# The next step's layer norm begun a step ahead, fills in odd slots, two v buffers and three dA buffers

**Trace summary.** The page is one execution under the profiler, slowest core; times in us unless marked ns, Lnnn a source line. Parts: engine busy times, 40 slices in busy tenths (PEclk is TensorE's granted clock), DMA queues, the critical chain, the costliest instruction groups (busy, mean ns, idle before and its releaser), DMA issues.

```text
span 21097.6 us, 191673 instructions
## 1 busy us (share of the span) xinstructions
PE 18408.8 (87%) x45506; PEld 7540.0 (36%) x46368; DVE 20038.9 (95%) x11904; ACT 11624.8 (55%) x12409; POOL 19962.6 (95%) x8174
## 2 busy tenths in 40 slices
PE   8888888888888888888888888888888888888888
PEld 3333333333333333333333333333333333333333
DVE  7999999999999999999999999999999999999999
ACT  5555555555555555555555555555555555555554
POOL 8999999999999999999999999999999999999998
PEclk9999999999999999999999999999999999999999
DMA  5555555555555555555555555555555555555555
GB/s 170 184 186 185 187 179 190 183 184 186 181 186 186 183 187 183 188 181 186 185 186 186 181 189 183 185 186 182 187 184 182 187 184 188 181 186 186 184 186 175
DMA packets 1101818, 3886.20 MB, mean 184 GB/s; under 512 B 147584, under 2 KB 158336, under 8 KB 1100416
## 3 DMA queue, kind: packets, MB, share of 16 engines
q1 hardware_dynamic: 1023616, 3733.38, 50.5%
q0 software_dynamic: 26112, 100.67, 2.7%
q10 hardware_dynamic: 50688, 36.88, 0.7%
HBM read 3744.62 MB, written 134.22 MB: 184 GB/s over the span
## 4 chain that ended last, share of the span: by engine, by line
issue 34%; DVE 20%; PE 19%; POOL 17%; ACT 4%; DMA 4%; DVEq 1%; ACTq 1%; POOLq 0%; SPq 0%
DVE ring L818 13%; PE y L676 11%; POOL ring L356 10%; DVE bv L802 6%; DMA c<-c_rows 4%; PE bv L666 3%; PE bank L694 3%; POOL delta L396 3%; ACT dA L507 2%; POOL parts L386 1%; PE bank L741 1%; DVE w L832 1%; POOL u L404 1%; POOL v L364 1%; POOL dbc L381 1%
## 5 line engine op out<-in xcount | busy, mean ns | idle before, releaser
L356 POOL TENSOR_TENSOR ring<-ring,c 128x1024 f32<-128x1024 f32 x6144 | 14327.9, 2372 | 209.8 <-DVE ring L818 200.8
L676 PE MATMUL y<-ring,ident 128*128 128x512 f32 x24576 | 11798.1, 608 | 620.3 <-POOL ring L356 526.8
L818 DVE TENSOR_TENSOR_SCAN ring<-dA,bv 128x1024 f32<-128x1024 f32 x5376 | 12021.6, 2271 | 100.2
L507 ACT ACTIVATE dA<-delta,a_step 128x1024 f32<-128x1024 f32 x5376 | 6022.4, 1146 | 2834.1 <-DVE ring L818 2238.9
L802 DVE TENSOR_TENSOR bv<-u,bv 128x1024 f32<-128x1024 f32 x5376 | 6332.4, 1214 | 844.7 <-POOL u L404 416.8
L676 PEld LDWEIGHTS y<-ring,ident 128*128 128x128 f32 x24576 | 4759.9, 195 | 4967.1 <-issue 3536.8
L666 PE MATMUL bv<-parts,select 128*128 128x512 bf16 x9890 | 3111.5, 390 | 1915.7 <-DVE ring L818 1856.0
L666 PEld LDWEIGHTS bv<-parts,select 128*128 128x128 bf16 x10752 | 729.5, 99 | 5732.1 <-DVE ring L818 5122.7
L507 ACT ACTIVATE bv<-delta,a_step 128x1024 f32<-128x1024 f32 x768 | 859.5, 1119 | 2426.8 <-DVE ring L818 2289.4
L364 POOL TENSOR_TENSOR v<-u,v 128x1024 f32<-128x1024 f32 x768 | 1812.3, 2360 | 124.6 <-DMA v<-c_rows 123.3
L818 DVE TENSOR_TENSOR_SCAN ring<-bv,v 128x1024 f32<-128x1024 f32 x768 | 1739.3, 2265 | 24.3 <-ACT bv L507 24.1
(11 more groups left out here) (65 smaller groups left out, 10686.0 us busy)
## 6 DMA issues: line engine op xcount, KB each, us to landing
c<-c_rows SPq DMA_DIRECT2D x6144, 512.0 KB, 4.5
v<-c_rows SPq DMA_DIRECT2D x768, 512.0 KB, 5.0
out_dram<-z POOLq DMA_DIRECT2D x96, 1024.0 KB, 11.9
pre<-out_dram SPq DMA_DIRECT2D x88, 1024.0 KB, 5.2
c_rows<-dbc ACTq DMA_DIRECT2D x192, 128.0 KB, 1.9
pre<-in_x_dram SPq DMA_DIRECT2D x8, 1024.0 KB, 5.0
out_dram<-in_x_dram SPq DMA_DIRECT2D x8, 1024.0 KB, 15.9
raw_w<-in_L_conv_proj_w_dram ACTq DMA_DIRECT2D x12, 256.0 KB, 5.3
```

What stands on the lines that cost most here:

```text
L356: nc.gpsimd.tensor_tensor(ring[k % NR][:], ring[k % NR][:], c_sb[k % NC][:], ALU.mult).then_inc(p_ready, 1)
L507: nc.scalar.activation(to[:], delta_of(d, s)[:, c, :], ACT.Exp, scale=a_step[s][:, c, n:n + 1]).then_inc(da_ready, 1)
L676: mm = pe.matmul(y[:, half(h)], ident[:], ring[k % NR][:, half(h)], start=(k % HALF_TILES == 0), stop=(k % HALF_TILES == HALF_TILES - 1), ...
L818: nc.vector.tensor_tensor_scan(h, a, b, 0.0, ALU.mult, ALU.add).then_inc(h_ready, 1)
```

**Timings so far.**

- median of three runs: 21095.15 us
- profiled execution, its own time: 21099.31 us
- its span: 21097.6 us
- VectorE (DVE) busy: 20038.9 us, 95%
- GpSimd (POOL) busy: 19962.6 us, 95%
- TensorE (PE) busy: 18408.8 us, 87%
- ScalarE (ACT) busy: 11624.8 us, 55%
- granted TensorE clock, mean: 0.979
- store of a step's result, issue to landing: 11.9 us

**Computes.**

```python
def _ssm(x, dbc_w, dtp_w, dtp_b, A_log, Dp):
    A = -jnp.exp(A_log)
    dbc = jnp.einsum('bld,ed->ble', x, dbc_w)
    delta, Bm, Cm = jnp.split(dbc, [DT_RANK, DT_RANK + D_STATE], axis=-1)
    delta = jax.nn.softplus(jnp.einsum('blr,dr->bld', delta, dtp_w) + dtp_b)
    dA = jnp.exp(delta[..., None] * A)
    dBu = delta[..., None] * Bm[:, :, None, :] * x[..., None]
    ...
    h = dA_t * h + dBu_t                    # scan over the 1024 tokens
    y = jnp.einsum('bdn,bn->bd', h, C_t)
    ...
    return y + x * Dp

def _block(x, p):
    xn = (x - mu) / jnp.sqrt(var + LN_EPS) * ln_g + ln_b
    xp = jnp.einsum('bld,ed->ble', xn, pw) + pb
    z = jax.nn.silu(xp)
    xf = jax.nn.softplus(jnp.einsum('bld,ed->ble', xp, cfw) + cfb)
    x1 = _ssm(xf, dbcw, dtpw, dtpb, alog, dp)
    xr = xp[:, ::-1, :]
    xb = jax.nn.softplus(jnp.einsum('bld,ed->ble', xr, cbw) + cbb)
    x2 = _ssm(xb, dbcw, dtpw, dtpb, alog, dp)[:, ::-1, :]
    return x1 * z + x2 * z + skip
```

**Patch.** Four things change. The tables are laid anew; slots with a negative number lie in the step before the one that would prepare them, so that the mean and the centring of step n+2 run at the end of step n (59, 61 and 63) and TensorE's fills lie in odd slots but for 12, 16 and 54 (16 and 54 are additions of x * D to y, under SKIPS). The v buffer becomes two, with their own semaphores. The dA buffers become three in place of four, and are handed round over the tiles that are not shared. The shared tiles lie elsewhere, still eight, and their loads and products are issued one tile earlier.

```diff
@@ -33,17 +33,19 @@
     assert DT == 2 and NH == 2 and BC == 32 and RANK == 32 and NB % 2 == 0
 
 
-    NDA, NR, NC = 4, 8, 4
+    NDA, NR, NC, NV = 3, 8, 4, 2
 
     SEED = 8
 
 
-    SHARED = (9, 19, 23, 29, 35, 45, 55, 59)
-    B_AHEAD, V_AHEAD = 5, 6
-
-
-    LAG, HELD = 5, 2
+    SHARED = (9, 15, 19, 27, 33, 39, 57, 61)
+    B_AHEAD, V_AHEAD = 6, 7
+
+
+    LAG, HELD = 5, -3
     FIRST = 6
+
+    EARLY = 10
     PARTS = 6
     PE_TURNS = (0, 1, 3, 4)
     ACT_TURNED = (0, 1, 3, 5)
@@ -51,22 +53,22 @@
 
 
     DIR_OF = (1, 0)
-    MEAN_AT, CENTRE_AT, SQUARE_AT = (3, 4), (8, 10), (7, 10)
-    VAR_AT, RSTD_AT, NORM_AT = (9, 11), (11, 15), (9, 16)
-    PROJ_AT, XP_AT = (15, 15, 19, 19), (16, 16, 19, 19)
-    CONV_AT = ((22, 23, 25, 27), (29, 31, 33, 35))
-    CONV_OUT_AT = ((21, 23, 28, 29), (29, 30, 33, 34))
-    XS_LOG_AT, XS_AT = ((31, 32), (35, 35)), (35, 39)
-    DBC_AT, DBC_OUT_AT = ((37, 39), (47, 49)), ((37, 39), (47, 48))
-    DTP_AT, DTP_OUT_AT = ((41, 41, 41, 42), (49, 51, 51, 51)), ((40, 41, 42, 42), (50, 50, 52, 52))
-    HI_AT, REST_AT, MID_AT, PARTS_AT = (40, 49), (44, 53), (45, 57), (47, 55)
-    DELTA_LOG_AT, DELTA_AT, U_AT = ((43, 47), (55, 55)), (47, 55), (47, 57)
-    DIAG_AT, A_STEP_AT = 49, 53
-    GATE_AT = 37
-    LOADX_AT = 50
-
-    W_AT = 55
-    SKIPS = ((13, 9), (51, 55))
+    MEAN_AT, CENTRE_AT, SQUARE_AT = (-5, -1), (-3, 0), (1, 1)
+    VAR_AT, RSTD_AT, NORM_AT = (1, 3), (4, 8), (6, 9)
+    PROJ_AT, XP_AT = (9, 11, 12, 15), (10, 13, 16, 17)
+    CONV_AT = ((19, 21, 23, 25), (27, 29, 31, 33))
+    CONV_OUT_AT = ((18, 20, 22, 24), (28, 30, 32, 34))
+    XS_LOG_AT, XS_AT = ((27, 28), (34, 34)), (28, 37)
+    DBC_AT, DBC_OUT_AT = ((35, 37), (43, 45)), ((35, 38), (47, 47))
+    DTP_AT, DTP_OUT_AT = ((39, 39, 41, 41), (47, 47, 49, 49)), ((39, 39, 41, 41), (48, 48, 50, 50))
+    HI_AT, REST_AT, MID_AT, PARTS_AT = (40, 48), (41, 49), (44, 52), (44, 51)
+    DELTA_LOG_AT, DELTA_AT, U_AT = ((44, 46), (54, 55)), (46, 53), (48, 57)
+    DIAG_AT, A_STEP_AT = 18, 21
+    GATE_AT = 42
+    LOADX_AT = 51
+
+    W_AT = 53
+    SKIPS = ((15, 16), (51, 54))
     FINISH = 2
     AHEAD = 3
     N_VEC = 7
@@ -121,7 +123,8 @@
         dA = [sb(f"dA{i}", [P, T]) for i in range(NDA)]
         ring = [sb(f"ring{i}", [P, T]) for i in range(NR)]
         c_sb = [sb(f"c{i}", [P, T]) for i in range(NC)]
-        v_sb = sb("v", [P, T])
+        v_sb = [sb(f"v{i}", [P, T]) for i in range(NV)]
+        assert len(SHARED) % NV == 0
 
 
         raw_w = sb("raw_w", [P, DT, D])
@@ -199,7 +202,7 @@
         c_stored = sem("c_stored")
 
         c_loaded = [sem(f"c_loaded{i}") for i in range(NC)]
-        vb_loaded = sem("vb_loaded")
+        vb_loaded = [sem(f"vb_loaded{i}") for i in range(NV)]
         vp_ready = sem("vp_ready")
 
         def tiles(it, k):
@@ -212,6 +215,21 @@
 
         def others(it, k):
             return it * len(SHARED) + sum(t < k for t in SHARED)
+
+
+
+        DA = {}
+        for k in range(TILES):
+            if k not in SHARED:
+                DA[k] = len(DA) % NDA
+        if DA[max(DA)] == DA[min(DA)]:
+            DA[max(DA)] = (DA[max(DA)] + 1) % NDA
+
+        def da_of(k):
+            return DA[k]
+
+        def da_gap(k):
+            return next(g for g in range(1, TILES + 1) if DA.get((k - g) % TILES) == DA[k])
 
         CHAINS = 4
         conv_chain = [0, 1]
@@ -239,22 +257,24 @@
 
             def turn(it, b, s, more, next_weights=no_weights):
 
-                slots(it, s, first, TILES, more > 0, next_weights)
+                slots(it, s, first, TILES, more, next_weights)
                 if more:
-                    slots(it + 1, 1 - s, 0, first, more > 1, no_weights, b)
+                    slots(it + 1, 1 - s, 0, first, more - 1, no_weights, b)
                 else:
                     tail(it, s, b)
 
             load_raw(0)
 
-            for k in range(alone):
+            for k in range(-EARLY, alone):
                 prepare(k, 0, 0)
             for part in range(PARTS):
                 weights(part, 0, 0)
             for k in range(alone, TILES):
                 prepare(k, 0, 0)
+            for k in range(-EARLY, FIRST - first):
+                prepare(k, 1, 1)
             begin()
-            slots(0, 0, 0, first, True, no_weights)
+            slots(0, 0, 0, first, 2, no_weights)
             with e.Fori(0, LAYERS - 1) as layer:
                 load_raw(layer + 1)
                 with e.Fori(0, NB // 2 - 1) as pair:
@@ -287,8 +307,8 @@
 
             def load_b(it, k, s):
                 d, n, i = (k // NS) % DIRS, k % NS, SHARED.index(k)
-                sp.wait_ge(h_ready, tiles(it, max((SHARED[i - 1] + 1) if i else (SHARED[-1] + 1 - TILES), -SEED)))
-                sp.dma_start(v_sb[:], c_rows[s, d, n:n + 1, :].to_broadcast([P, T])).then_inc(vb_loaded, 16)
+                sp.wait_ge(h_ready, tiles(it, max((SHARED[i - NV] + 1) if i >= NV else (SHARED[i - NV] + 1 - TILES), -SEED)))
+                sp.dma_start(v_sb[i % NV][:], c_rows[s, d, n:n + 1, :].to_broadcast([P, T])).then_inc(vb_loaded[i % NV], 16)
 
             def load_x(n, src, b):
 
@@ -360,8 +380,10 @@
                 c, d = k // HALF_TILES, (k // NS) % DIRS
                 if k == SHARED[0]:
                     pool.wait_ge(u_ready, it * 2 + 2)
-                pool.wait_ge(vb_loaded, others(it, k + 1) * 16)
-                nc.gpsimd.tensor_tensor(v_sb[:], u_of(d, s)[:, c, :], v_sb[:], ALU.mult).then_inc(vp_ready, 1)
+                i = SHARED.index(k)
+                v = v_sb[i % NV][:]
+                pool.wait_ge(vb_loaded[i % NV], it * (16 * len(SHARED) // NV) + 16 * (i // NV + 1))
+                nc.gpsimd.tensor_tensor(v, u_of(d, s)[:, c, :], v, ALU.mult).then_inc(vp_ready, 1)
 
             def prepare(k, n, s):
                 for h in range(NH):
@@ -420,10 +442,12 @@
                         finish(it - 1, 1 - s, ended)
                     if more:
                         prepare(k, it + 1, 1 - s)
+                    if more > 1:
+                        prepare(k - TILES, it + 2, s)
 
             def tail(it, s, b):
                 pool.wait_ge(gated, it * DT + DT)
-                nc.gpsimd.memset(v_sb[:, 0:1], 0.0)
+                nc.gpsimd.memset(v_sb[0][:, 0:1], 0.0)
                 finish(it, s, b)
 
             def begin():
@@ -502,8 +526,8 @@
                     act.wait_ge(h_ready, tiles(it, k - 1))
                     to = bv[k % 2]
                 else:
-                    act.wait_ge(h_ready, tiles(it, k + 1 - NDA))
-                    to = dA[k % NDA]
+                    act.wait_ge(h_ready, tiles(it, k + 1 - da_gap(k)))
+                    to = dA[da_of(k)]
                 nc.scalar.activation(to[:], delta_of(d, s)[:, c, :], ACT.Exp,
                                      scale=a_step[s][:, c, n:n + 1]).then_inc(da_ready, 1)
 
@@ -613,6 +637,8 @@
                     tile_exp(it, k, s)
                     if more:
                         prepare(k - AHEAD, it + 1, 1 - s)
+                    if more > 1:
+                        prepare(k - AHEAD - TILES, it + 2, s)
 
             assert RSTD_AT[1] < min(XP_AT)
             run_layers(weights, slots, prepare, nothing, nothing, load_raw, act, FIRST + AHEAD, RSTD_AT[1] + 1)
@@ -744,6 +770,8 @@
             fills = {*MEAN_AT, *VAR_AT, *PROJ_AT}
             for j in range(DIRS):
                 fills |= {*CONV_AT[j], *DBC_AT[j], *DTP_AT[j]}
+            fills = {f % TILES for f in fills}
+            assert W_AT + PARTS - 1 < TILES + MEAN_AT[0]
             due, at = [], -LAG
             for k in range(TILES):
                 now = []
@@ -808,10 +838,10 @@
                 dve.wait_ge(summed, tiles(it, k + 1 - NR))
                 if k in SHARED:
                     dve.wait_ge(vp_ready, others(it, k + 1))
-                    a, b = bv[k % 2][:], v_sb[:]
+                    a, b = bv[k % 2][:], v_sb[SHARED.index(k) % NV][:]
                 else:
                     dve.wait_ge(v_ready, own(it, k + 1))
-                    a, b = dA[k % NDA][:], bv[k % 2][:]
+                    a, b = dA[da_of(k)][:], bv[k % 2][:]
                 h = ring[k % NR][:]
                 if d:
                     h, a, b = h[:, ::-1], a[:, ::-1], b[:, ::-1]
@@ -847,6 +877,9 @@
                     if more:
                         for i in range(2):
                             prepare(k + i, it + 1, 1 - s)
+                    if more > 1:
+                        for i in range(2):
+                            prepare(k + i - TILES, it + 2, s)
 
             def tail(it, s, b):
                 finish(it, s, 1)
```

**After the run.** Change in run time: -1.7%.

The changed kernel takes 20750.43 us (median of 4 runs, 20748.77 to 20764.17) against 21100.39 us (4 runs) beside it: ratio 0.9834, 95% interval 0.9817 to 0.9851. The time fell by 350 us, to 125 us above the forecast and inside the stated range.

A forecast was written before the change was run, and what follows sets the result against it. VectorE and GpSimd were taken to bound the kernel together, with a floor a little above 20039 us. From 21095 us, less 280 for u and 260 for TensorE, plus 70 of new waits: 20625 us, range 20440 to 20930.

The forecast's parts named there:

- u: VectorE's wait for u at the end of each step: 280 of 325 us were to go.
- the bound and the floor: Whole kernel: VectorE and GpSimd bound it together, busy times unchanged, so the floor is a little above 20039 us.
- the lighter load of GpSimd from tile 38 to 57: GpSimd loses one XS addition (about 4.5 us) and one product with B (2.33 us), bringing u some 3 us early.
- the vanished wait for rstd at tile 10: GpSimd's 6.02 us of standing for rstd at tile 10 disappears, letting it be level with VectorE again in time.
- where TensorE's waits are: 274 waits, 1.24 us each, three a step behind fills in even slots 4, 22, 42; 260 of 340 us go.
- called 16 free: New even slots 12, 16 and 54 lie where the next replication is left out for a shared tile.
- the new waits: Waits from fewer dA buffers, crowded tiles and the store: 0.5 to 1 us a step, about 70 us.
- the store of the result: The projection's copy at tile 10 waits for the store issued at tile 5, 11.9 us long; within the 70 us.
- the crowded tiles 39 to 42: These tiles hold eight post-processing operations and the gate while ScalarE runs less far ahead; within the 70 us.
- The other side: ScalarE, held at store and crowded tiles, starves scans 8 us a step, 770 us: about 21330 us; slower 0.08.

**Why the time fell, and where the prediction held and missed.**

**What the time is made of.** VectorE works 20039 us before and 20048 after, GpSimd 19963 and 19955; the change saved 359.5 us of VectorE's idle time, which is the 350 us measured and 10 us of longer instructions. 237 us are waits for u, 211 us are waits for the replicated rows of B, and new waits took 89 us back (44 for the mean, 21 for ScalarE, 18 for v, 6 for y). No single part carries it. With the layer norm begun early alone the kernel took 0.45% less, with fills moved to odd and less crowded slots alone 0.22% less, with both 0.92% less, with all tables and the old buffers 1.43% less, and with the new buffers too 1.66% less.

**The main cause** is that two waits of VectorE in every step shrank together: for GpSimd, late with u at the end of a step (325 to 88 us), and for TensorE, whose fills stood ahead of a replication (340 to 129 us). Together matters. With the fills alone TensorE's waits fell by 172 us and the wait for u rose by 135: VectorE only arrived sooner at a GpSimd that was still late. In the kernel after, moving one convolution from slot 21 to 22 added 236 us, and nothing was given back: GpSimd just waited 236 us more for scans. With the norm late again, and the fills pressed together by it, VectorE waited 398 us more for TensorE, and the whole gain was gone.

**Right: the bound and the floor.** The prediction took VectorE and GpSimd as bound together, with unchanged busy times. Those moved by under 10 us.

**Right in direction, over-sized: u.** It counted 280 of 325 us. The wait for u fell by 237, and 44 us of waiting for the mean are new around the same point of the step, so the net is 193 us. Two reasons were given for it: the lighter load of GpSimd from tile 38 to 57, and the vanished wait for rstd at tile 10.

The second is not one. In the kernel before GpSimd stands idle 7.6 us a step for rstd and is level with VectorE again at tile 38, where it waits for a scan, 93.5 us in 95 steps. With the norm early it is level at the same tile, for 93.4 us, and with norm and fills together VectorE still waited 4.1 us a step for the mean behind a late product. In the new tables with the norm late again, GpSimd stood 5.8 us a step for rstd, and the wait for u was 0.7 us a step all the same.

The first holds, as far as the runs go. With the old tables from tile 38 on, VectorE waited 2.5 us a step or more for u and the mean at the end of the step, whatever else was changed; with the new tables and new buffers it waited 0.7 to 1.1 us there for u. It is not the tables alone: with the new tables and the old buffers 156 us of waiting for v and 76 us for TensorE stood near the end of the step, in place of u. Moving an addition from 39 to 37 and a shared tile from 45 to 43, alone, lowered the wait for u by 86 us, but the kernel took 1.27% more, as the move exposed another fill and VectorE came later to u. The size was taken from GpSimd being level at tile 38. In the kernel after it is level last at tile 26, and on the way from there it waits 130 us for TensorE's dbc and 91 us for ScalarE's parts, 2.3 us a step, which the prediction had put at nothing. That these waits are the missing part is argued; no run took them out.

**Wrong: where TensorE's waits are.** The prediction read 274 waits as three a step, behind the fills of slots 4, 22 and 42, because those are even. The count by tile says otherwise. Slot 22 was one, 1.26 us at tile 25. The largest, 1.61 us at tile 54, stood behind the odd slot 51, which held three delta fills, an addition of x * D and a wait for ScalarE. The third was at the start of the step, behind tile 1, 0.67 us in 64 steps, and none stood behind slot 4. Slot 42 cost nothing, since tile 45 was shared and had no replication; when the shared tile was moved to 43, it cost 1.91 us a step. The size came out near all the same, by luck: 211 us and not 260. A new wait of 0.55 us at tile 21 remains, where TensorE, in the step that was read, runs without a pause from the fills and additions of slots 15 and 16 on. The prediction had called 16 free.

**Right in size, wrong in place: the new waits.** It put them at 70 us; they are 89, half of them for the mean, which it did not name. ScalarE does wait for the store of the result, 84.3 us over 59 waits, the longest 2.8 us, but VectorE does not feel it, nor the crowded tiles 39 to 42: all its 44.7 us of waiting for ScalarE stand at tile 9 of the first step of seven layers, 6.4 us each. In two more layers it waits there for GpSimd's v, 13.6 us. ScalarE issues the loads of the next weights just before and starts no exponential for 19.4 us. With four dA buffers and one v all waits for ScalarE were 6.7 us, so this is what the missing dA buffer costs.

**The mean and the clock.** Of the 44 us for the mean, 37 stand behind tile 1, in 38 steps. TensorE's addition ahead of the mean waits some 2.7 us for a late product of GpSimd in most steps, with or without that wait. What parts them is TensorE's granted clock, as a mean over the 4.7 us ahead of the centring: 0.53 to 0.71 in the 38 steps that have the wait, 0.98 to 1.00 in the 56 that have none.

**The other side did not happen:** the prediction's strongest way to a slower kernel was a ScalarE that starves the scans for 8 us a step; its share of VectorE's waiting rose by 21 us in 96 steps.

**What is missing.** The forecast was a fall of 470 us. Of the 120 us that did not come, 43 are u, 49 the replications, 19 the new waits and 10 the longer instructions of VectorE.

**The buffers.** With the tables of the kernel after, going back to one v and four dA buffers cost some 50 us, with intervals that overlap, and GpSimd waited 547 us for v. With only the early norm and the fills, going forward to two v and three dA cost 50 us, 46 of them as waits for ScalarE: GpSimd's 637 us of waiting for v became 907 us of waiting for scans, and VectorE's waits did not shrink. Four dA and two v buffers together were not tried.

**What to carry to other kernels.**

When two engines are each busy to 95% and feed each other, cutting one's waits is paid back by the other's until both are cut; read which of them waits for which at the end of a step before pricing a move. An idle time makes a result late only if it comes after the last tile at which the two stand level: GpSimd's 7.6 us a step of waiting for rstd came before it, and u was no later for it. Attribute an in-order engine's delays by counting tiles through the timeline, not by a rule of even and odd: a job is free where the next urgent one is absent, and moving what made it absent exposes it. And a wait may only change its name: sum what is waited for at one point of the step.

**What the hardware showed that was not expected.**

A late GpSimd can cost more than its lateness, since a TensorE that stood idle sometimes comes back slow. In the kernel before, at the end of a step, four matmuls took 3.42 us that take 1.88 elsewhere, after a wait of 2.96 us:

```profile
8183.16 3.42 PE L676 MATMUL y<-ring,ident 128*128 128x512 f32 x4 [2.96 <-POOL ring L356]
```

and the windows of busy times give the granted clock of that stretch (PEclk, the third number from the end):

```profile
8183.00:8186.50 3.50, 3.34 (x5) 1.26 (x6) 3.15 (x2) 1.60 (x3) 3.50 (x3) 0.58 0.45 154
```

A mean of 0.58 is mostly the lower of the clock's two levels, 1.2 and not 2.4 GHz. The Trainium skill says in "TensorE: Matmul & The Clock Gate", "What's actually happening", that the slow clock is the default and activity releases it. The traces agree in that the mean over the run is 0.98 and every slow stretch read here lay behind such a wait. But like waits were not always followed by one. With one convolution moved to an even slot, TensorE stood idle for 2.12 us ahead of it in the step at 8230 us and in that at 9535 us; the clock over the matmuls that followed was 1.00 in one and 0.67 in the other, and VectorE waited 1.27 us in 60 steps and 2.96 us in 35. So the price of a fill that VectorE waits for is two prices, and the slower came in a third of the steps.

The other surprise is how long ScalarE takes to issue the fourteen loads of the next layer's weights: its queue shows one of them at 6.72 us and most at under 1 us, and they fill nearly all of the 19.4 us ahead of the exponential of tile 9 in the kernel after:

```profile
1845.56 6.72 ACTq L484 DMA_DIRECT2D raw_vec<-in_L_conv_convb_b_dram  x1
...
1854.90 1.12 ACT L531 ACTIVATE bv<-delta,a_step 128x1024 f32<-128x1024 f32 x1 [19.40 <-issue]
```

```profile
1856.23 2.29 DVE L848 TENSOR_TENSOR_SCAN ring<-bv,v 128x1024 f32<-128x1024 f32 x1 [8.21 <-ACT bv L531]
```

VectorE waits 8.21 us of it.
